# Scores and the layer's last product of a graph network, computed in groups of four tiles

## What was changed

`score_phase` is written anew: no staging buffer, TensorE turns the tile straight from the node table; buffers, semaphores and instructions of ScalarE and VectorE are for groups of four tiles (25 = 6 x 4 + 1; the relations are one group); the loop is unrolled. `conv_phase` is new and takes the place of `dense_phase` for the last product.

```diff
+            GROUPS = [range(i, min(nt, i + 4)) for i in range(0, nt, 4)]
             with ExitStack() as ctx:
-                stage = sb(name + "_stage", [T, 2, D], F32, ctx)
-                tT = sb(name + "_tT", [D, 2, T], F32, ctx)
-                act = sb(name + "_act", [T, 2, 4 * D], F32, ctx)
-                prod = sb(name + "_prod", [T, 2, 4, D], F32, ctx)
-                psT = ctx.enter_context(nc.psum_tensor(name + "_psT", [D, 2, 512], F32))
-                psW = ctx.enter_context(nc.psum_tensor(name + "_psW", [T, 2, 512], F32))
+                tT = sb(name + "_tT", [D, 2, 4, T], F32, ctx)
+                act = sb(name + "_act", [T, 2, 4, 4 * D], F32, ctx)
+                prod = sb(name + "_prod", [T, 2, 4, 4 * D], F32, ctx)
+                psT = ctx.enter_context(nc.psum_tensor(name + "_psT", [D, 2, 4, T], F32))
+                psW = ctx.enter_context(nc.psum_tensor(name + "_psW", [T, 2, 4, 4 * D], F32))
                 sem = lambda n: take_sem(ctx, f"{name}_{n}")
-                staged, turned, copied, multiplied, squashed, weighted, summed = map(
-                    sem, ["staged", "turned", "copied", "multiplied", "squashed", "weighted", "summed"])
+                turned, copied, multiplied, squashed, weighted, summed = map(
+                    sem, ["turned", "copied", "multiplied", "squashed", "weighted", "summed"])
                 block = ctx.enter_context(nc.Block())
+
+                @block.tensor
+                def _(pe):
+                    def turn(g):
+                        if g >= 2:
+                            pe.wait_ge(copied, g - 1)
+                        for j, t in enumerate(GROUPS[g]):
+                            last = nc.tensor.transpose(psT[:, g % 2, j, 0:rows], table[0:rows, t, :], ident[0:rows, 0:rows])
+                        last.then_inc(turned, 1)
+
+                    def multiply(g):
+                        pe.wait_ge(copied, g + 1)
+                        if g >= 2:
+                            pe.wait_ge(squashed, g - 1)
+                        for j in range(len(GROUPS[g])):
+                            last = nc.tensor.matmul(psW[0:rows, g % 2, j, :], tT[:, g % 2, j, 0:rows], w_ap, start=True, stop=True,
+                                                    skip_group_check=True)
+                        last.then_inc(multiplied, 1)
+                    turn(0)
+                    for g in range(len(GROUPS)):
+                        if g + 1 < len(GROUPS):
+                            turn(g + 1)
+                        multiply(g)
+
+                @block.scalar
+                def _(act_e):
+                    def copy(g):
+                        act_e.wait_ge(turned, g + 1)
+                        if g >= 2:
+                            act_e.wait_ge(multiplied, g - 1)
+                        m = len(GROUPS[g])
+                        nc.scalar.activation(tT[:, g % 2, 0:m, 0:rows], psT[:, g % 2, 0:m, 0:rows], ACT.Copy).then_inc(copied, 1)
+                    copy(0)
+                    for g, tiles in enumerate(GROUPS):
+                        if g + 1 < len(GROUPS):
+                            copy(g + 1)
+                        act_e.wait_ge(multiplied, g + 1)
+                        if g >= 2:
+                            act_e.wait_ge(weighted, g - 1)
+                        m = len(tiles)
+                        nc.scalar.activation(act[0:rows, g % 2, 0:m, :], psW[0:rows, g % 2, 0:m, :], ACT.Tanh).then_inc(squashed, 1)
...
                 @block.vector
                 def _(dve):
+                    for g, tiles in enumerate(GROUPS):
+                        m = len(tiles)
+                        dve.wait_ge(squashed, g + 1)
+                        if g >= 2:
+                            dve.wait_ge(summed, g - 1)
+                        nc.vector.tensor_tensor(prod[0:rows, g % 2, 0:m, :], act[0:rows, g % 2, 0:m, :],
+                                                att_ap[0:rows, :].unsqueeze(1).to_broadcast([rows, m, 4 * D]), ALU.mult).then_inc(weighted, 1)
+                        dve.wait_ge(weighted, g + 1)
+                        nc.vector.tensor_reduce(result[0:rows, tiles[0]:tiles[-1] + 1, :].rearrange("p a k -> p (a k)"),
+                                                prod[0:rows, g % 2, 0:m, :].rearrange("p a (k d) -> p (a k) d", d=D), AX.X, ALU.add).then_inc(summed, 1)
...
+        def conv_phase(name, table, w_ap, ent):
+
+            GROUPS = [range(i, min(NT, i + 4)) for i in range(0, NT, 4)]
+            with ExitStack() as ctx:
+                zT = sb(name + "_zT", [T, 2, 4, T], F32, ctx)
+                psT = ctx.enter_context(nc.psum_tensor(name + "_psT", [T, 2, 4, T], F32))
+                psO = ctx.enter_context(nc.psum_tensor(name + "_psO", [T, 2, 512], F32))
+                sem = lambda n: take_sem(ctx, f"{name}_{n}")
+                turned, copied, multiplied, added = map(sem, ["turned", "copied", "multiplied", "added"])
+                block = ctx.enter_context(nc.Block())
+
+                @block.tensor
+                def _(pe):
+                    def turn(g):
+                        if g >= 2:
+                            pe.wait_ge(copied, g - 1)
+                        for j, t in enumerate(GROUPS[g]):
+                            last = nc.tensor.transpose(psT[:, g % 2, j, :], table[:, t, :], ident[:, :])
+                        last.then_inc(turned, 1)
+                    turn(0)
+                    for g, tiles in enumerate(GROUPS):
+                        if g + 1 < len(GROUPS):
+                            turn(g + 1)
+                        pe.wait_ge(copied, g + 1)
+                        if g >= 2:
+                            pe.wait_ge(added, g - 1)
+                        for j in range(len(tiles)):
+                            last = nc.tensor.matmul(psO[:, g % 2, j * D:(j + 1) * D], zT[:, g % 2, j, :], w_ap, start=True, stop=True,
+                                                    skip_group_check=True)
+                        last.then_inc(multiplied, 1)
+
+                @block.scalar
+                def _(act):
+                    for g, tiles in enumerate(GROUPS):
+                        act.wait_ge(turned, g + 1)
+                        if g >= 2:
+                            act.wait_ge(multiplied, g - 1)
+                        m = len(tiles)
+                        nc.scalar.activation(zT[:, g % 2, 0:m, :], psT[:, g % 2, 0:m, :], ACT.Copy).then_inc(copied, 1)
+
+                @block.vector
+                def _(dve):
+                    for g, tiles in enumerate(GROUPS):
+                        dve.wait_ge(multiplied, g + 1)
+                        y = ent[:, tiles[0]:tiles[-1] + 1, :].rearrange("p a d -> p (a d)")
+                        nc.vector.tensor_tensor(y, y, psO[:, g % 2, 0:len(tiles) * D], ALU.add).then_inc(added, 1)
...
-                    def residual(ln, tile, ps):
-                        y = ent[:, tile, :].rearrange("p a d -> p (a d)")
-                        ln.step(nc.vector.tensor_tensor(y, y, ps, ALU.add))
-                    dense_phase(tag + nm + "_conv", [Z], [wo[:, l, :]], residual, 1)
+                    conv_phase(tag + nm + "_conv", Z, wo[:, l, :], ent)
```

## What the kernel has to compute

```python
def _node_scores(h, W, att):                      # W 64 x 128, two heads
    t = jnp.tanh((h @ W).reshape(h.shape[0], HEADS, DIM))
    return jnp.einsum('mhd,hd->mh', t, att)

for l in range(L_LAYERS):                         # two layers
    x = ent
    h = _layernorm(x, ln_gamma[l], ln_beta[l])
    s_h = _node_scores(h, W_h[l], att_h[l])
    s_t = _node_scores(h, W_t[l], att_t[l])
    s_r = _node_scores(relation_embed, W_r[l], att_r[l])
    ...                                           # edge softmax, three propagation steps
    conv = Z.reshape(n, HEADS * DIM) @ W_o[l]
    ent = conv + x
```

## The kernel as it stood

| | before |
|---|---|
| median of three runs | 4806.59 us (4804.35 to 4813.03) |
| profiled execution | 4809.53 us, its span 4807.8 us |
| PE, PEld busy | 3641.0 us (76%), 3267.6 us (68%) |
| DVE, ACT busy | 3795.1 us (79%), 2948.4 us (61%) |
| mean granted TensorE clock | 0.839 |
| L212 transposes of nodes (scores), x50 | mean 396 ns |
| L217 products of nodes (scores), x100 | mean 701 ns |
| L1051 transposes, L1058 products (last product), x50, x100 | mean 447, 431 ns |

### One profiled run, no edit

One profiled execution on the slowest core, in us unless ns is written; L12 is line 12 of the kernel. 1 busy time (PEld: TensorE's weight loads), 2 busy tenths in 40 slices (PEclk: granted clock), 3 DMA queues, 4 the chain that ended last, 5 costly groups with the idle time before them and its releaser, 6 DMA issues. The chain is left out here.

```text
span 4807.8 us, 140245 instructions
## 1 busy us (share of the span) xinstructions
PE 3641.0 (76%) x56405; PEld 3267.6 (68%) x56406; DVE 3795.1 (79%) x4337; ACT 2948.4 (61%) x2795; POOL 157.8 (3%) x113
## 2 busy tenths in 40 slices
PE   1667777777758747688699979954778869998994
PEld 0556666666635427677599979942767759997994
DVE  4999877777721235799899989953579989999995
ACT  0999805777720023588588868832358858876883
POOL 0323300000000000000000000000000000000000
PEclk9766658999987755799899989965579989998996
DMA  1111183333344229433233223302943323323330
GB/s 37 45 62 53 40 304 123 136 136 136 136 172 144 89 85 325 178 106 108 81 110 111 94 103 110 115 14 93 328 169 109 109 77 115 110 88 110 109 113 17
DMA packets 115348, 565.07 MB, mean 118 GB/s; under 512 B 21346, under 2 KB 22370, under 8 KB 111964
## 3 DMA queue, kind: packets, MB, share of 16 engines
q1 hardware_dynamic: 104364, 501.02, 29.4%
q10 hardware_dynamic: 10800, 61.44, 3.1%
HBM read 479.37 MB, written 83.05 MB: 117 GB/s over the span
## 5 line engine op out<-in xcount | busy, mean ns | idle before, releaser
L2157 PE MATMUL f_l_spread_gps<-f__parts,f_l_spread_ot 128*128 128x128 bf16 (+1 forms) x22500 | 1193.8, 212 | 170.1 <-DMA f_l_spread_ot<-onehots 136.6
L2217 ACT ACTIVATE f_l_spread_halves<-f_l_spread_gw 128x1280 fp32r<-128x1280 f32 (+1 forms) x750 | 958.0, 1277 | 552.2 <-PE f_l_spread_aps L2168 331.2
L2157 PEld LDWEIGHTS f_l_spread_gps<-f__parts,f_l_spread_ot 128*128 128x128 fp8e4 x22500 | 1086.5, 98 | 235.9 <-DMA f_l_spread_ot<-onehots 137.8
L2168 PE MATMUL f_l_spread_aps<-f_l_spread_halves,f_l_spread_wide 128*128 128x256 f32 (+1 forms) x7500 | 1075.2, 290 | 118.2 <-DVE f_l_spread_halves L2191 117.3
L2186 DVE TENSOR_TENSOR f_l_spread_gw<-f_l_spread_gps,f__w_edge 128x1280 f32<-128x1280 f32 x750 | 1115.0, 1487 | 38.7 <-PE f_l_spread_gps L2157 38.1
L2191 DVE TENSOR_TENSOR f_l_spread_halves<-f_l_spread_gw,f_l_spread_halves 128x1280 fp32r<-128x1280 f32 (+1 forms) x750 | 1117.9, 1491 | 1.9 <-ACT f_l_spread_halves L2217 1.7
L2168 PEld LDWEIGHTS f_l_spread_aps<-f_l_spread_halves,f_l_spread_wide 128*128 128x128 f32 x7500 | 941.8, 189 | 143.5 <-issue 134.6
L2210 ACT ACTIVATE f_l_spread_wide<-f_l_spread_ot 128x1280 fp32r<-128x1280 fp8e4 x750 | 943.1, 1257 | 0.0
L953 ACT ACTIVATE f_out<-f_psT 128x1024 fp8e4<-128x1024 f32 (+1 forms) x350 | 325.3, 938 | 253.6 <-PE f_psT L894 246.2
L856 DVE TENSOR_TENSOR f_out<-iotab,f_lows 128x1024 fp8e4<-128x1024 bf16 (+1 forms) x350 | 371.2, 1103 | 6.1 <-DVE f_lows L850 6.0
L642 ACT ACTIVATE arranged<-sent 128x3600 bf16<-128x3600 bf16 x25 | 228.9, 9158 | 90.5 <-DVE sent L497 90.5
(11 more groups left out here) (269 smaller groups left out, 3916.4 us busy)
## 6 DMA issues: line engine op xcount, KB each, us to landing
f_l_spread_ot<-onehots SPq DMA_DIRECT2D x300, 800.0 KB, 4.3
onehots<-f_out ACTq DMA_DIRECT2D x75, 800.0 KB
f_ids<-f_id_dram SPq DMA_DIRECT2D x25, 1600.0 KB, 8.0
f_near_count<-edge_counts SPq DMA_DIRECT2D x50, 800.0 KB, 4.3
f_l_otd<-onehots SPq DMA_DIRECT2D x50, 800.0 KB
f_l_ots<-onehots SPq DMA_DIRECT2D x50, 800.0 KB, 6.8
f_l_os<-onehots SPq DMA_DIRECT2D x50, 800.0 KB, 7.3
attr<-in_edge_attr SPq DMA_DIRECT2D x24, 1024.0 KB, 5.1
```

The lines of the kernel that those rows point to most:

```text
L2157: last = nc.tensor.matmul(gps[:, (NS * n + i) % 2, j, 0:F], ot[:, n, 0, c * T:(c + 1) * T], table[:, c // BCH, part, :], start=(part == 0) ...
L2168: last = nc.tensor.matmul(aps[:, n, 0:2 * GW], wide[:, (NS * n + i) % 2, j, :], halves[:, (NS * n + i) % 2, j, :, :].rearrange("p k w -> p ...
L2217: nc.scalar.activation(halves[:, b, :, 0, :], gw[:, i, :, :], ACT.Copy).then_inc(high, 1)
```

## Timing with the edit

| | before | after |
|---|---|---|
| median | 4807.13 us (4804.35 to 4813.03, 4 runs) | 4624.47 us (4616.67 to 4633.86, 4 runs) |
| profiled span | 4807.8 us | 4620.0 us |
| PE, DVE, ACT busy | 3641.0, 3795.1, 2948.4 us | 3580.2, 3759.6, 2929.2 us |

The account below looks back on a forecast made before the run. It took handover waits, not an engine, to bound the blocks, with TensorE setting the pace afterwards. Scores 104, last products 62 and relations 2 sum to 168 us off 4806.6, so 4638 us, between 4615 and 4660.

Parts of the forecast that it names:

- the blocks were bound by no engine: Second layer's score block: 85.5 us, PE busy 38.6, DVE 24.4; last product 53.7 us; the rest is waits.
- what they lose the program loses: Barriers part the blocks, so a touched block's lost length shortens the program: 168 us of 4806.6 in all.
- the waits were short instructions handing to the next engine: Score blocks and last product: waits from handovers, two buffers and a loop; one handover for four tiles leaves TensorE nearly without waits.
- TensorE sets the pace of the scores: Scores: 25 x (0.85 + 0.25) = 27.5 us, with start and tail 33, saving 52 us in each layer.
- the clock stays at half: TensorE's clock stays at 0.50 in the changed blocks; at full clock another 30 us or so would go.
- the last product takes 23 us: Last product: 25 x (0.57 + 0.25) = 20.5 us, with start and tail 23, saving 31 in each layer.
- the relations save 2 us: Relations: their one group is a serial chain and saves about 2 us.
- The other side: Straight-line code starves engines, or moved buffers slow the spread stages: some 4% of program, about 4820 us; slower given 0.01.

## Afterwards

### Why the prediction was right, and where it was not

The forecast was 4638 us in a range of 4615 to 4660, faster; 4624.5 was measured. The sum was 168 us of saving, the medians differ by 183.

The main cause of the measured outcome: before the change, VectorE copied tile t + 2 to the staging buffer only after it had finished tile t, and TensorE turned tile t + 2 ahead of the product of tile t + 1. So copy, transpose, the product of the tile before, tanh and the two VectorE passes followed each other in one cycle for every tile, with TensorE idle for over half of it. With the loop written out and nothing else, the kernel took 4751.9 us; with the same instructions and the copy one tile earlier in VectorE's order, 4640.1 us. Taken apart in this order, the 183 us are 55 for the loop, 112 for the cut of the cycle, 16 for the groups, and for the copies themselves nothing in the medians and 6 us in the lengths of the blocks. In another order the shares are others: groups of four made while the cycle was still closed gave 70 us (4751.9 to 4682.4), as four tiles then share one round of it, and dropping the copies gave the last 58.

Point by point:

- That the blocks were bound by no engine, and that what they lose the program loses: right. 185 of the 187.8 us between the two traced spans lie in the changed blocks (scores 85.8 to 32.9 us in each layer, last product 54.0 to 14.4 and 16.1).
- That the waits were short instructions handing to the next engine, to be cut by making the handovers one for four tiles: this step had the cause wrong. With every handover of single tiles kept, the copy one tile earlier alone took off 112 us, and single tiles without copies kept all but 16 us of the gain. The waits lay in the order of the programs, which let no tile's work start before that of another had come back to VectorE. The change happened to drop the copy that closed the cycle, and the sum asked only that TensorE be nearly without waits, whatever had caused them: that the number fitted in spite of this was luck.
- That TensorE sets the pace of the scores at 1.10 us a tile, with start and tail 33 us: 32.9 measured, by two errors that cancel. TensorE did set the pace, but at 1.17 us a tile (4.70 us a group of four, in which a product took 0.93 us up to the next transposes and not 0.85), 29.3 us from its first to its last instruction where 27.5 were forecast. Beside it there was no start of 2 us, and the tail was 3.5.
- That the clock stays at half: right in the scores (0.50 in both layers, with TensorE busy for 29.3 of 32.9 us) and in the second last product (0.50). In the first one it rose near the end, 0.59 over the block, which gave 1.7 us. The Trainium skill's page "TensorE: Matmul & The Clock Gate" advises, in "Why this matters for your kernels", to keep TensorE continuously busy to reach the full clock; on these f32 blocks the trace does not bear that out, 15.8 of 16.1 us busy in the second last product and still 0.50.
- That the last product takes 23 us: this term was mis-sized, 14.4 and 16.1 measured, and it is nearly all of the gap between forecast and result. A 64-column f32 product was taken at 0.57 us, a little above the 0.55 of the first network's layer, where three took 1.66. There a 64-row product stands between 128-row ones. With the 64-row products of eight tiles put first, the three took 1.33 us and the program 15.7 us less by its span; in the last product, where all have 128 rows, they took 0.40 each. The Trainium skill's page "TensorEngine Tiling (Array Packing)" says in "Key Properties" that a change of the tiling mode drains TensorE. If going from 64 rows to 128 is such a change, the trace agrees in kind: products next to one of the other height started 0.57 to 0.62 us apart, those of one height 0.43 (that the PSUM bank, which changes at the same places there, has a part in it was not ruled out by a run). The rest of the gap is start and tail, which were put at 2.5 us and came to under 1 beyond the pace of 25 tiles (16.1 less 25 x 0.61).
- That the relations save 2 us: 11.1 to 9.3.
- The other side, that code written out could starve the engines of instructions: it did not happen in the change (138 instruction packets for 135). It did happen to a neighbour of it: the same kernel with groups of one tile took 4712.8 us, with 191 packets, with attention stages that nobody had touched 26 and 52 us longer, and 4640.6 us and 138 packets once 75 idle products had moved TensorE's code along. So the risk was real, smaller than the 4% named for it, and decided by position and not by how much code there is.

### What to carry to other kernels

Where an engine both feeds a pipeline and drains it, look where the feeding instruction stands in its program: behind the drain of a tile that is still on its way it closes a cycle through every engine, and moving it one tile earlier was worth 112 us here, where groups of four alone gave 70, and 16 once the cycle was cut. Take the price of an instruction from a row whose neighbours are like those it will have; a 64-column f32 product cost 0.55 us, the mean of three that change height twice, and 0.43 and 0.40 among its like. When an edit makes an untouched loop slower, compare the packets of the instruction queue in that stretch before looking for a reason in the edit.

### What the runs showed of the hardware

- The place of a loop's code matters: with the same loop and the same work, 50 or 15 instruction packets in the second attention stage, 264.2 or 210.3 us. In the trace it reads as waits for issue in the middle of a row of equal products.
- f32 products of 64 rows, written to one PSUM bank, by turns with two of 128 rows, written to another: 1.66 us for three; with those of eight tiles sorted by height, 1.33 us.
- Steady f32 work left TensorE's granted clock at 0.50 through blocks in which it was busy for 89 to 98% of the time; once, late in a 14 us block, it rose. In the first network's layer it stood at 1.00 at the start and fell to 0.50 with TensorE busy without a pause; three 64-column f32 products took 0.95 us there before it fell and 1.66 after.
